# Splitting the delta-rule stage of a decoder layer into head, rest and late part, with one order table

## The diff under test

A is cut in three. A1 is `sums` to `T8` of the inverse, A2 is the rest of the inverse and the state up to `o1`, L is `mix` to the first norm. A run now holds A2 and L of one element and A1 of the next. L has bank 2 (shared with F) and buffers of its own (`late`, `ms`, `vg`), A has banks 0 and 1, R has bank 3 to itself. `stream` issues nothing except for elements 0 and 7. The order is one list for all stages. The taps are cut in 49 pieces of two, 32 of them beside the A1 of their element and 17 beside its A2. `pre`, `y` and `th` become smaller.

```diff
-    A=["sums", "k_tok", "k_chan"] + INVERSE + LATE,
+HEAD = INVERSE.index("W")
+    A2=INVERSE[HEAD:] + ["u0", "S0", "u1", "o1"],
+    L=["mix", "ms", "statT", "hid", "logit", "fuse", "gate", "rms", "oT", "attn", "norm"],
+    A1=["sums", "k_tok", "k_chan"] + INVERSE[:HEAD],
...
-TAPS_AT = [3, 3, 3, 5, 3, 4, 4, 4, 4, 3, 4, 4, 5, 2, 4, 9, 4, 4, 4, 6, 2, 4, 0, 3, 4, 4]
+TAPS_HERE, TAPS_NEXT = [2] * 17, [2] * 32
+ORDER = (
+    "T2 R B A2 R T2 B B A2 A2 A2 T2 R A2 R B T2 T2 B A2 R R B R F T2 A2 T2 T2 B T2 R B F A2 "
+    "B R T2 T2 F A2 F T2 A2 B B F A2 B R A2 R A2 T2 T2 R R T2 A2 T2 T2 B B R F F F A2 B L "
+    "T1 B F T1 A2 L B B R B A1 L T1 T1 A1 B B T1 L T1 T1 T1 T1 T1 A1 B T1 B T1 L A1 L B T1 "
+    "B A1 B B T1 L B T1 T1 A1 T1 T1 T1 L T1 A1 A1 A1 B T1 L T1 T1 A1 T1 T1 T1 B L T1 L A1 "
+    "T1 T1 B T1 T1 T1"
+).split()
...
-        F = bank_ring(ctx, nc, "F", F_USES, psum[3:4])
-        A = bank_ring(ctx, nc, "A", A_USES, psum[0:3])
+        F = bank_ring(ctx, nc, "F", F_USES, psum[2:3])
+        L = bank_ring(ctx, nc, "L", L_USES, psum[2:3])
+        A = bank_ring(ctx, nc, "A", A_USES, psum[0:2])
         R = bank_ring(ctx, nc, "R", R_USES, psum[3:4])
...
             def stream(ring, i, use, n):
+                if not (isinstance(i, int) and i in (0, B - 1)):
+                    return
...
-                waits = {"gramT": 8, "T8T": 5, "T32T": 5, "TT": 5}
-                    if name in waits:
-                        stream(A, i, f"{name}0", waits[name])
...
+            def stage_l(i):
                 yield "mix"
...
                 pe.wait_ge(sem["taps"], total("taps", i, PER["taps"]))
+                if not (isinstance(i, int) and i + 1 >= B):
+                    wait_read(F, pe, i + 1, "q_proj")
+                bank = take(L, pe, i, "mix")
...
+                act.activation(vg[:, :, :], vt[:, :, :], ACT.Copy)
...
-            run(A=stage_a(0), F=stage_f(1))
-            run(A=stage_a(1), B=stage_b(0), F=stage_f(2))
-            run(A=stage_a(2), B=stage_b(1), R=stage_r(0), F=stage_f(3))
+            run(A1=stage_a1(0))
+            run(A2=stage_a2(0), F=stage_f(1), L=stage_l(0), A1=stage_a1(1))
+            run(A2=stage_a2(1), B=stage_b(0), F=stage_f(2), L=stage_l(1),
+                A1=stage_a1(2))
+            run(A2=stage_a2(2), B=stage_b(1), R=stage_r(0), F=stage_f(3), L=stage_l(2),
+                A1=stage_a1(3))
             with pe.Fori(2, B - 2) as i:
-                run(A=stage_a(i + 1), B=stage_b(i), R=stage_r(i - 1), F=stage_f(i + 2))
-            run(A=stage_a(B - 1), B=stage_b(B - 2), R=stage_r(B - 3))
+                run(A2=stage_a2(i + 1), B=stage_b(i), R=stage_r(i - 1), F=stage_f(i + 2),
+                    L=stage_l(i + 1), A1=stage_a1(i + 2))
+            run(A2=stage_a2(B - 1), B=stage_b(B - 2), R=stage_r(B - 3), L=stage_l(B - 1))
             run(B=stage_b(B - 1), R=stage_r(B - 2))
```

More of the change, by code:

```diff
@@ L55 @@
           + [f"{s}{c}" for s in INVERSE for c in range(NC)]
-          + ["u0", "wT1", "S0", "o0", "u1", "o1"]
-          + ["mix", "ms", "statT", "hid0", "hid1", "logit", "oT", "attn"])
+          + ["u0", "wT1", "S0", "o0", "u1", "o1"])
+L_USES = ["mix", "ms", "statT", "hid0", "hid1", "logit", "oT", "attn"]
 B_USES = (["x1T", "Qc", "off", "Kt", "Vt", "Qt"]
@@ L100 @@
 )
-TAPS_AT = [3, 3, 3, 5, 3, 4, 4, 4, 4, 3, 4, 4, 5, 2, 4, 9, 4, 4, 4, 6, 2, 4, 0, 3, 4, 4]
[L103 to L112, removed]
+TAPS_HERE, TAPS_NEXT = [2] * 17, [2] * 32
+SEGMENTS["T2"], SEGMENTS["T1"] = list(range(len(TAPS_HERE))), list(range(len(TAPS_NEXT)))
+ORDER = (
[5 rows of a table added]
+).split()
 def order(names):
-    return [(name, segment) for n in range(LAST) for name in "ABRFT" if name in names
-            for at, segment in zip(BESIDE[name], SEGMENTS[name]) if at == n]
+    ahead = {name: iter(SEGMENTS[name]) for name in names}
+    return [(name, next(ahead[name])) for name in ORDER if name in names]
 def run(**stages):
@@ L256, in decoder_layer @@
         xt_sb = sb("x_tok", [P, NC, D])
-        pre = sb("pre", [P, 3, 2, 3 + T])
-        y = sb("y", [P, 3, 2, T])
-        th = sb("th", [P, 3, 2, T])
+        pre = sb("pre", [P, 2, 3 + T])
+        y = sb("y", [P, 2, T])
+        th = sb("th", [P, 2, 2, T])
         qk = sb("qk", [P, 2, 2, T])
@@ L269, in decoder_layer @@
         vt = sb("vt", [P, NC, D])
+        vg = sb("v_gate", [P, NC, D])
         vb = sb("vb", [P, NC, D])
@@ L286, in decoder_layer @@
         acc = sb("acc", [P, 3, 2, T])
-        y1 = W[0][0][:, :, :].rearrange("p (a h) t -> p a (h t)", a=2)
-        ms = W[0][2][:, :, :].rearrange("p (a h) t -> p a (h t)", a=2)
+        late = [sb(f"late{n}", [P, 2, T]) for n in range(2)]
+        y1 = late[0]
+        ms = sb("ms", [P, 2, T])
         st = sb("st", [P, NC, 3 * H])
         gst = sb("gst", [P, T])
-        hdn = [W[n][1][:, :, :].rearrange("p (a h) t -> p a (h t)", a=2) for n in range(2)]
+        hdn = late
         lg = sb("lg", [P, NC * H, 3])
@@ L296, in decoder_layer @@
         wts = sb("wts", [P, NC * H, 3])
-        o1 = W[1][2][:, :, :].rearrange("p (a h) t -> p a (h t)", a=2)
+        o1 = late[1]
         o2 = sb("o2", [P, NC, D])
@@ L301, in decoder_layer @@
         rrms = sb("rrms", [P, NC * H])
-        oT = W[1][0][:, :, :].rearrange("p (a h) t -> p a (h t)", a=2)
+        oT = late[0]
         bns = sb("bns", [P, NC, 6])
@@ L627, in stage_f @@
                 pe.wait_ge(sem["xT_in"], total("xT_in", i, 16))
-                if not (isinstance(i, int) and i < 3):
-                    wait_read(R, pe, i - 3, "pos")
+                if not (isinstance(i, int) and i < 2):
+                    wait_read(L, pe, i - 2, "attn")
                 chan_product(F, i, "k_proj", wqkv_sb[:, 1, :, :], xT_sb)
@@ L634, in stage_f, with inverse_steps @@
                 chan_product(F, i, "q_proj", wqkv_sb[:, 0, :, :], xT_sb)
[L636 to L659, removed]
+            def inverse_steps(i):
                 def chunk(c):
@@ L711, in stage_a, with stage_a1, stage_a2 @@
                                                   [f"T32T{c}"])
-                waits = {"gramT": 8, "T8T": 5, "T32T": 5, "TT": 5}
-                for name in INVERSE:
-                    yield name
-                    if name in waits:
-                        stream(A, i, f"{name}0", waits[name])
+                return steps
+            def stage_a1(i):
+                yield "sums"
+                bank = take(A, pe, i, "sums")
+                stream(A, i, "sums", 4)
+                pe.wait_ge(sem["sq"], total("sq", i, 2))
+                for c in range(NC):
+                    for t in range(2):
+                        for hf in range(2):
+                            at = c * 8 + t * 4 + hf * 2
+                            mm(wide(bank, at, 2), sq[:, t, hf, c * P:(c + 1) * P],
+                               widened(headsel_sb[:, :]))
+                for c in range(NC):
+                    for k in range(2):
+                        last = mm(wide(bank, 16 + c * H, H), xT_sb[:, k, c * P:(c + 1) * P],
+                                  widened(wb_sb[:, k, :]), k == 0, k == 1)
+                last.then_inc(A["filled"], 1)
+                yield "k_tok"
+                turn_chans(A, i, "k_tok", qk[:, 1, :, :])
+                pe.wait_ge(sem["silu"], total("silu", i, 2))
+                turn_chans(A, i, "v_tok", vpad[:, :, PAD:])
+                yield "k_chan"
+                stream(A, i, "k_chan", 4)
+                turn_tiles(A, i, "k_chan", kn, "k_tok")
+                steps = inverse_steps(i)
+                for name in INVERSE[:HEAD]:
+                    yield name
+                    for c in range(NC):
+                        steps[name](c)
+            def stage_a2(i):
+                steps = inverse_steps(i)
+                for name in INVERSE[HEAD:]:
+                    yield name
                     for c in range(NC):
@@ L772, in stage_a @@
                                   acc[:, j // 2, j % 2, :], k == 0, k == 2)
-                last.then_inc(A["filled"], 1)
+                last.then_inc(L["filled"], 1)
                 yield "ms"
-                token_product(A, i, "ms", y1, cmix_sb, "mix")
+                token_product(L, i, "ms", y1, cmix_sb, "mix")
                 yield "statT"
-                stream(A, i, "statT", 6)
+                stream(L, i, "statT", 6)
                 pe.wait_ge(sem["stat"], total("stat", i, 3))
-                bank = take(A, pe, i, "statT")
+                bank = take(L, pe, i, "statT")
                 for c in range(NC):
                     last = turn(bank[0:3 * H, c * P:(c + 1) * P], st[:, c, :])
-                last.then_inc(A["filled"], 1)
+                last.then_inc(L["filled"], 1)
                 yield "hid"
-                stream(A, i, "hid0", 6)
+                stream(L, i, "hid0", 6)
                 pe.wait_ge(sem["xTf_in"], total("xTf_in", i, 16))
                 for n in range(2):
-                    bank = take(A, pe, i, f"hid{n}", "statT")
```

(141 more changed lines are left out.)

41 lines of the change are left out of this document (18 added, 23 removed).

## What the kernel has to compute

```python
def _forward(hidden_states, ...):                      # attention with the delta rule
    q = short_conv_silu(hidden_states @ Wq, conv_q_w)  # k, v alike; 4 taps
    beta = jax.nn.sigmoid(hidden_states @ Wb)
    delta_out, _S = delta_rule_chunkwise(q, k, v, beta)    # triangular inverse, then state
    ms_out = multiscale_conv(v, ms_w3, ms_w15, ms_w31, kernel_mix_w, channel_mixer_w)
    gate_features = jnp.concatenate([hidden_states, bn(ms_out), bn(delta_out), bn(v)], -1)
    hdn = jax.nn.gelu(gate_features @ fusion_w1 + fusion_b1, approximate=False)
    wts = jax.nn.softmax((hdn @ fusion_w2 + fusion_b2).reshape(b, L, h, 3), -1)
    o = wts[..., 0:1] * ms_out + wts[..., 1:2] * delta_out + wts[..., 2:3] * v
    o = o * jax.lax.rsqrt(jnp.mean(o * o, -1, keepdims=True) + 1e-05) * o_norm_w
    return o.reshape(b, L, h * dv) @ Wo
x = _layernorm(x + attn(x))
x = _layernorm(x + xattn(ctx_1024, x))       # 16 heads, 5 sampled positions each
x = _layernorm(x + ffn(x))                   # 8 experts, top 2, capacity
```

## Where the time went without the edit

| | us |
|---|---|
| median of 3 runs (lowest, highest) | 1595.76 (1594.57, 1597.27) |
| the profiled execution, its span | 1600.05, 1598.2 |
| busy: TensorE (PE) | 1284.7, 80% |
| busy: VectorE (DVE) | 1055.2, 66% |
| busy: ScalarE (ACT) | 737.7, 46% |
| busy: GpSimd (POOL) | 397.5, 25% |
| the 736 taps with an addend (line 1285, DVE) | 326.9 |
| the 496 `stream` matmuls (line 557, PE) | 133.8 |

### Its profile

One profiled execution on the slowest core, in us unless ns is written; L12 is line 12 of the kernel. 1 busy time (PEld: TensorE's weight loads), 2 busy tenths in 40 slices (PEclk: granted clock), 3 DMA queues, 4 the chain that ended last, 5 costly groups with the idle time before them and its releaser, 6 DMA issues. The chain is left out here.

```text
span 1598.2 us, 25750 instructions
## 1 busy us (share of the span) xinstructions
PE 1284.7 (80%) x9008; PEld 1039.2 (65%) x9008; DVE 1055.2 (66%) x2387; ACT 737.7 (46%) x1185; POOL 397.5 (25%) x303
## 2 busy tenths in 40 slices
PE   4886898688879778887888798788765299999992
PEld 3674776576567557755765675576443189999992
DVE  4976865895689378748856893785343256776764
ACT  1321765476365636554653556366467033333320
POOL 4203103331322241133113222411112112322223
PEclk8998999899899989998999899899777599999996
DMA  7100000000100000000001000000200114444314
GB/s 301 45 1 24 5 1 21 8 22 1 28 8 15 8 22 11 11 22 9 22 1 28 9 15 2 21 9 14 105 11 13 49 22 104 125 138 108 96 21 125
DMA packets 37827, 64.07 MB, mean 40 GB/s; under 512 B 8573, under 2 KB 27494, under 8 KB 34762
## 3 DMA queue, kind: packets, MB, share of 16 engines
q1 hardware_dynamic: 28250, 44.75, 8.5%
q0 software_dynamic: 9456, 17.71, 5.1%
HBM read 39.36 MB, written 22.09 MB: 38 GB/s over the span
## 5 line engine op out<-in xcount | busy, mean ns | idle before, releaser
L1285 DVE SCALAR_TENSOR_TENSOR acc<-vpad,msw,acc 128x256 f32<-128x256 f32 x736 | 326.9, 513 | 5.1
L1000 ACT ACTIVATE nhat<-bank 120x512 f32<-120x512 f32 x320 | 174.0, 601 | 68.6 <-PE bank L557 67.9
L557 PE MATMUL bank<-ixp,sel 97*120 97x256 bf16 x640 | 116.1, 298 | 62.5 <-ACT nhat L1000 49.3
L1107 ACT ACTIVATE nhat<-nhat 120x2048 f32<-120x2048 f32 x80 | 153.5, 1919 | 4.4
L557 PE MATMUL bank<-masks 128*128 128x512 bf16 x496 | 133.8, 409 | 23.0 <-DVE o L1392 15.0
L1000 ACT ACTIVATE W<-bank 128x512 f32<-128x512 f32 x168 | 95.7, 598 | 106.6 <-PE bank L557 61.4
L1783 POOL TENSOR_TENSOR prod<-gs,Qs 128x512 f32<-128x512 f32 x40 | 52.4, 1310 | 369.7 <-ACT gs L1000 248.4
L557 PE MATMUL bank<-w_part,hT_part 128*128 128x256 f32 x1152 | 140.1, 284 | 0.0
L557 PEld LDWEIGHTS bank<-w_part,hT_part 128*128 128x128 f32 x1152 | 138.7, 192 | 0.0
L557 PE MATMUL bank<-xeT_part,w_part 128*128 128x512 f32 (+1 forms) x768 | 137.2, 340 | 1.5 <-DVE xeT_part L1595 1.5
L557 PEld LDWEIGHTS bank<-ixp,sel 97*120 97x120 bf16 x640 | 74.9, 143 | 92.1 <-ACT nhat L1000 71.3
(11 more groups left out here) (257 smaller groups left out, 2540.2 us busy)
## 6 DMA issues: line engine op xcount, KB each, us to landing
w<-in_w SPq DMA_DIRECT2D x16, 1024.0 KB, 9.4
expert_in<-gs POOLq DMA_DIRECT2D x6, 1056.0 KB, 13.1
xe<-expert_in SPq DMA_DIRECT2D x8, 792.0 KB, 6.3
xT<-in_xT SPq DMA_DIRECT2D x8, 256.0 KB, 2.8
xT_fusion<-in_xT SPq DMA_DIRECT2D x8, 256.0 KB, 2.6
x_tok<-in_x_tok SPq DMA_DIRECT2D x8, 256.0 KB, 2.6
y_rows<-x SPq DMA_DIRECT2D x8, 256.0 KB, 3.6
fx<-y_rows SPq DMA_DIRECT2D x8, 256.0 KB, 5.1
```

The costliest lines, as they stand in the source:

```text
L557: return nc.tensor.matmul(o, lhsT, rhs, start=first, stop=last)
L1000: nc.scalar.activation(dst, view(bank), func, **kw).then_inc(was_read(ring, use), 1)
L1107: act.activation(nhat[half][:, :, :], nhat[half][:, :, :], ACT.Relu, scale=-1.0, bias=1.0).then_inc(sem["nhat"], 1)
L1285: ins = dve.scalar_tensor_tensor(dst, src, w, dst, ALU.mult, ALU.add)
```

## Expected

The prediction took the late part's exposed serial chain to lengthen each period, with no engine full. Sum: 1595.8 - 100 (five periods) - 10 (first two runs) - 15 (last) + 20 (extra head) = 1491 us; range 1440 to 1550.

## Measured

Run time went down by 7.0%.

The kernel after takes 1483.56 us (median; 1481.88 to 1486.53) beside 1595.55 us for the kernel before on the same chip. The ratio is 0.9299, with a 95% interval of 0.9282 to 0.9316. The span of the profiled execution fell from 1598.2 to 1484.4 us, by 113.8 us. VectorE was busy 1055.2 us before and 1109.9 us after, although it has the same 2387 instructions; TensorE fell from 1284.7 to 1179.6 us.

The account below looks back on a forecast made before the run.

Parts of the forecast that it names:

- The late part as an exposed chain, and the period: Loop period end: a serial chain of 41 us without taps; next head and 64 taps beside it, period 147.4 to 127 us.
- the three waits of VectorE that I gave as the chain's: Late part, last write of vpad to normalized x: VectorE waits 7.95, 4.42 and 4.89 us at a time.
- VectorE's floor of 114 us: Loop period: VectorE's 102 us busy plus some 12 us of small gaps bound the period near 114 us.
- The streams: TensorE in the loop: stream matmuls take about 16.7 us of its 121 us per period, and leaving them out frees that.
- floor of 104 us: Loop period: TensorE without streams needs about 104 us.
- The ends: Outside the full periods: first two runs save 10 us together, last run saves 15, extra head at the start costs 20.
- the extra head at the start: Start of the kernel: an extra head of about 35 us, only partly paid back, counted as 20 us added.
- the first two runs: First two runs of the pipeline, with less beside A: should save 10 us together.
- the last run: Last run of the pipeline, with no head left in it: should save 15 us.
- the forecast of 1491 us: Whole kernel: predicted time 1491 us, 8 times in 10 between 1440 and 1550; faster by over 0.2% with 0.9.
- The rival: Loop: clock falls towards 0.7 without streams and shared banks wait; period 150 us, time about 1612 us; slower with chance 0.07.
- the two banks for the inverse: Rival's loop: two banks for the inverse, and one shared by F and L, make the interleaved chains wait on one another.

## Afterwards

### Why the prediction was right, and where its steps were off

The main cause of the gain is that the late part of one element (the multiscale mix, the gate, the norm) now runs beside the head of the next. With only these two put one behind the other again, and the rest of the change kept, the kernel took 1628.5 us, 145 us more than the 1483.6 of the changed one and 33 more than the 1595.8 of the old one; its period went from 131.2 to 150.2 us. The old order without the `stream` matmuls, which has neither the overlap nor the rest of the change, has a period of 150.1 us; so banks, buffers and the split of the taps alone bring nothing that can be seen. Leaving the streams out is the smaller part: with them back in, the kernel took 1526.5 us.

**The late part as an exposed chain, and the period.** I said that the late part stands alone in 41 of 147 us, and that laying the next head beside it brings the period to 127 us. The mechanism holds. The size held for the first two full steps (126.4 and 126.7 us) and not for the other three (131.5, 131.0 and 131.8). The five steps brought 86.1 us instead of 100. The 4 to 5 us come in the first 15 to 18 us of a step: in the step of 126.7 us the first `Tb` of the inverse starts 15.0 us in, in the later ones at 17.7 to 18.4. In the step of 131.0 us TensorE's wait for it, within the first 19 us, is 4.3 us instead of 0.6. There VectorE stands 2.17 us without waiting for anything the profile shows, once per turn of the loop (2.86, 2.17 and 2.17 us in the three steps):

```profile
666.75 2.44 DVE L1319 SCALAR_TENSOR_TENSOR acc<-vpad,msw,acc 128x256 f32<-128x256 f32 x6
671.36 1.67 DVE L1319 SCALAR_TENSOR_TENSOR acc<-vpad,msw,acc 128x256 f32<-128x256 f32 x4 [2.17 <-issue]
```

In the step that holds the passage from straight code into the loop the same taps run as one group of ten without a hole (4.03 us), and so they do where the loop is left. VectorE's branch instruction stands at 667.80 us in the trace, and two packets of a DMA queue marked "instruction", 8 KB each, follow between 668.4 and 669.6 us, where the hole begins. So the hole belongs to the jump back; that the whole 4 to 5 us of the step do was not tried. With 32 of the 98 taps narrowed to 8 of 256 columns the steps show the same difference: 120.4 and 122.2 us without a jump, 126.1 to 126.4 with one. In the kernel before, no step showed it (145.9 to 148.1 us). One reading was off too: of the three waits of VectorE that I gave as the chain's, the last (4.89 us, for `prod`) was for the sampled attention of another element.

**VectorE's floor of 114 us.** I scaled 96.0 us of busy time to 102 and added 12 for gaps. Over whole periods it had been 104.7, and after the change the same instructions are busy 113.5 us. This was an under-sized term. The 8.8 us more are in the main instructions that last longer beside GpSimd's; see the last section. With 32 taps narrowed the period fell by 5.0 us for 8.5 us less of VectorE, so this still isn't the only limit; the same edit in the old kernel gave 6.0 for 7.7 us, so VectorE was no more of a limit after the change than before it.

**The streams.** I took them as 16 us freed on TensorE, and as part of a floor of 104 us. TensorE's busy time did fall to 104 to 107 us. But freeing it was not the gain: in the old kernel, leaving the streams out made it slower, 1610.4 us beside 1595.8. In the new one, putting them back cost 43 us and left most of the gain, 1526.5 us.

**The ends.** For the extra head at the start I counted 20 us, and 19.6 came. For the first two runs I counted a saving of 10 together, and the step between the first two `x` is 9.9 shorter. For the last run I counted 15, and 37.9 came (142.6 to 104.7 us). That is the term most mis-sized. The last run of the old kernel still held the whole of element 7, head included, and was nearly as long as a full one. In the new kernel its head and 64 of its taps are done in the run before, and VectorE's busy time in this step goes from 93.8 to 63.3 us; I had weighed it as a mere end. The two misses, +14 in the periods and -23 at the end, cancel in the main by luck; the forecast of 1491 us against 1483.6 looks better than its terms were.

**The rival.** I named a clock that falls towards 0.7 without streams, a period of 150 and a time of 1612 us. No row gave the 0.7, and the 1612 does not follow from my own terms: a period of 150 in place of 127 makes the sum 1595.8 + 13 - 10 - 15 + 20 = 1604 us. The granted clock in the loop was 0.92 to 0.94 before and 0.92 to 0.95 after. The fear had a true core: where the overlap is missing as well, the clock is 0.86 to 0.89 and the period 150 to 151 us, in three kernels. With the overlap real work fills holes of TensorE that the streams had filled with work nobody reads. Of the two banks for the inverse, as of the shared one, no run isolated the price; together with the buffers and the split of the taps it doesn't show, 150.2 us beside 150.1 with the old three banks.

### What to carry to other kernels

When no engine is full over a period, look for a stretch in which one serial chain stands alone, and lay the independent head of the next item beside it; taking just that overlap out again is the proof of what gave the gain (here 19 us a period). Work that only keeps the clock up must be weighed anew after each change of order: here it was worth 2.9 us a period in the holes and cost 6.9 us once they were filled. In a pipelined loop, count the prologue and the epilogue as own terms, from the rows of the first and last item; here the last run alone gave a third of the gain, 37.9 us, and the extra head at the start took 19.6 back.

### What the runs showed of the hardware

VectorE's instructions last longer beside some of GpSimd's, and the new order makes this happen more often. The two sums of the gate (`late<-late,o` in the kernel after) took 691 to 694 ns in each of their eight occurrences before; after, their medians are 1642 and 1767 ns. Before, then after (count, duration ns min/median/max):

```profile
L1374 DVE TENSOR_TENSOR W<-W,o x8: 691/692/694, 125.5 to 1130.0; 128x512 f32<-128x512 f32 x8
L1377 DVE TENSOR_TENSOR W<-W,o x8: 691/691/693, 126.3 to 1130.7; 128x512 f32<-128x512 f32 x8
```

```profile
L1426 DVE TENSOR_TENSOR late<-late,o x8: 693/1642/1646, 130.3 to 1013.4; 128x512 f32<-128x512 f32 x8
L1429 DVE TENSOR_TENSOR late<-late,o x8: 679/1767/1786, 139.4 to 1015.9; 128x512 f32<-128x512 f32 x8
```

One of them, on VectorE, and what GpSimd did meanwhile:

```profile
771.82 1.76 DVE L1429 TENSOR_TENSOR late<-late,o 128x512 f32<-128x512 f32 x1
```

```profile
770.29 1.32 POOL L1815 TENSOR_TENSOR XT<-XT,masks 128x512 f32<-128x512 f32 x1
771.58 1.46 POOL L1852 TENSOR_TENSOR x_bo<-x,xb 128x512 f32<-128x512 f32 x1
```

GpSimd's `x_bo` ends at 773.04, VectorE's sum at 773.58; the 0.54 us between is near the 0.69 us that the sum takes alone, and GpSimd's times are rough in a profile. The Trainium skill, "SBUF — State Buffer", section "SBUF: two separate sides", says that VectorE and GpSimd share one pair of ports, taken as "an exclusive lock, not a bandwidth split" and held for a whole instruction, among others by a VectorE instruction with two SBUF inputs against a GpSimd operation that reads SBUF. The rows of the sum, which has two SBUF inputs, agree, as `x_bo` reads `x` and `xb`. A tiny operation lasts longer too: `beta`, 128 x 8 with one tensor as its input, took 171 to 186 ns in every element before and up to 1977 ns after.

Counted over one step of each kernel, the VectorE instructions that last over 0.15 us longer than fast ones of their shape (the tenth percentile) add up to 5.8 us of excess in the kernel before and 14.3 us in the kernel after, and a GpSimd instruction was under way beside each. That is nearly the whole growth from 104.7 to 113.5 us. With the late part and the head one behind the other, and the rest of the change kept, it is 10.2 us, so about half of the growth comes from the rest of the new order and not from the overlap.

TensorE's granted clock was lower where it had less to do. The numbers are means over a stretch of its two levels, 1.2 and 2.4 GHz, as a share of 2.4. In the same stretch of a period of the old order (from `bth` on for 36 us) the clock was 0.91 with the streams, in which TensorE did 172 matmuls, and 0.81 without them, with 154. Over a period it was 0.86 to 0.89 in the three kernels that have neither streams nor overlap, and 0.92 to 0.95 where the next head's work fills the holes. The Trainium skill, "TensorE: Matmul & The Clock Gate", section "What's actually happening", says of the two levels that "the default state is throttled, and activity releases the throttle"; these rows agree.

At the jump back of the loop VectorE stood 2.2 to 2.9 us with nothing to wait for, just after two packets of 8 KB on a DMA queue marked "instruction". The steps with a jump are 131.0 to 131.8 us, those without 126.4 and 126.7; no run isolated how much of these 4 to 5 us is the jump's.
